# Local attention's tap products divided by parity of key tiles, with wider collecting and placing matmuls

### What does this kernel compute?

```python
def layer0(x, w_qkv, w_kg, b_kg, alpha, beta, w_proj):
    qkv = jnp.einsum('oc,bchw->bohw', w_qkv, x)
    q, k_, v = jnp.split(qkv, 3, axis=1)
    q_flat = q.reshape(B, h, d, L)
    k_patch = _extract_patches(k_, 3, 1).reshape(B, h, d, k2, L)
    v_patch = _extract_patches(v, 3, 1).reshape(B, h, d, k2, L)
    logits = jnp.einsum('bhdl,bhdkl->bhkl', q_flat, k_patch)
    attn = jax.nn.softmax(logits, axis=2)
    attn_out = jnp.einsum('bhkl,bhdkl->bhdl', attn, v_patch)
    kernel = jnp.einsum('hkc,bhcl->bhkl', w_kg_g, qkv.reshape(B, h, 3 * C // h, L)) + b_kg
    conv_out = jnp.einsum('bhkl,bhdkl->bhdl', kernel, v_patch)
    return jnp.einsum('oc,bchw->bohw', w_proj, alpha * conv_out + beta * attn_out)

x = x + layer0(_gn(x), ...)
x = x + modulated_deformable_conv(_gn(x), w_off, b_off, w)
```

### What was edited?

The two halves of a chunk's products are now the odd and the even key tiles, so that each bank holds eight query rows against tiles of one parity. VectorE writes both halves of a head into one E buffer of 128 x 1024, arranged so that the rows of one class of taps (`OWN` or `BORDER`) lie at an even distance; four such buffers replace the eight. One matmul then collects, or places, a class of taps for all eight rows of the chunk, instead of four rows. The logits' bank is no longer zeroed first; a tile outside the image is replaced by a product with zeros. `ext` comes once for each chunk, and `sel` of a chunk comes after `ext` of the next. The softmax's mixing chain loses two instructions: the multiplication by alpha's counterpart is fused, and the last subtraction writes bfloat16 itself.

```diff
-NE_BUF = 8
+NE_BUF = 4
...
     def scores(b, c):
-        for bank in range(2):
-            while bank == 1 and c + 1 < NCH and (b, c + 1) not in have_kv:
+        for par in (ODD, EVEN):
+            while par == EVEN and c + 1 < NCH and (b, c + 1) not in have_kv:
                 yield IDLE
             for hp in range(2):
-                yield ("s", b, c, bank, hp)
-            yield IDLE
-            yield ("ext", b, c, bank)
+                yield ("s", b, c, par, hp)
+        yield IDLE
+        yield ("ext", b, c)
+        have_logits.add((b, c))
...
-        while c > 0 and (b, c - 1) not in have_x1:
+        while c > 0 and (b, c - 1) not in have_x1 or c + 1 < NCH and (b, c + 1) not in have_logits:
             yield IDLE
         for hp in range(2):
-            for bank in range(2):
-                yield ("sel", b, c, bank, hp)
+            for of in (OWN, BORDER):
+                yield ("sel", b, c, of, hp)
...
-TILES = (((1, 1, 5, 0), (2, 3, 7, 4)), ((-1, 0, 1, 0), (0, 0, 3, 1), (3, 5, 8, 4), (4, 7, 8, 7)))
+ODD, EVEN = 0, 1
+TILES = (((-1, 0, 1), (1, 1, 5), (3, 5, 8)), ((0, 0, 3), (2, 3, 7), (4, 7, 8)))
...
-PLACES = ((1, 4, 1), (0, 4, 3))
-ROWS = (((2, 2, 1), (1, 2, 3)), ((0, 6, 1), (0, 5, 2)))
-def columns(ap, four, r):
-    first, outer, inner = four
-    return bass.AP(ap.tensor, ap.offset + W * first + r, [ap.ap[0], (W * outer, 2), (W * inner, 2), (3, (W + 2 - r) // 3)])
+def columns(ap, r):
+    return bass.AP(ap.tensor, ap.offset + r, [ap.ap[0], (2 * W, 4), (W, 2), (3, (W + 2 - r) // 3)])
+def paired_columns(ap, of, r):
+    return bass.AP(ap.tensor, ap.offset + 2 * W * of + r, [ap.ap[0], (4 * W, 4), (W, 2), (3, (W + 2 - r) // 3)])
+def two_rows(ap, first, outer, inner):
+    return bass.AP(ap.tensor, ap.offset + W * first, [ap.ap[0], (W * outer, 2), (W * inner, 2), (1, 2 * W)])
+FOR_TAPS = {ODD: (2, 8, 2), EVEN: (0, 8, 6)}
+BY_TILE = {OWN: (0, 4, 10), BORDER: (8, 4, -6)}
...
-        s_band = sb("s_band", [P, 2, CH], BF16)
+        s_band = sb("s_band", [P, 3, 2 * W], BF16)
-        E = [sb(f"E{i}", [P, CH]) for i in range(NE_BUF)]
+        E = [sb(f"E{i}", [P, 2 * CH]) for i in range(NE_BUF)]
...
                 elif kind == "s":
+                            if 0 <= 4 * c + t < 4 * NCH:
+                                mm = e.matmul(to, k_view(g + t // 4)[part, hp, P * (t % 4):P * (t % 4) + P],
+                                              QB[g % 2][part, hp, W * lo:W * hi], start=True, stop=True)
+                            else:
+                                mm = e.matmul(to, s_zero[part, :], s_band[part, 0, 0:W], start=True, stop=True)
...
                 elif kind == "ext":
-                        e.matmul(BK[banks.place["lg", g]][:, :], s_zero[:, :], s_band[:, 0, :], start=True, stop=False)
-                    e.wait_ge(*freed(("s", g, bank, 3)))
+                    e.wait_ge(*freed(("s", g, EVEN, 3)))
                     for of in (OWN, BORDER):
                         for r in range(3):
                             for h in range(4):
-                                mm = e.matmul(columns(BK[banks.place["lg", g]][32 * h:32 * h + 32, :], ROWS[bank][of], r),
-                                              s_selx[:, 2 * r + of, :],
-                                              columns(E[prods.place["s", g, bank, h]][:, :], PLACES[of], r),
-                                              start=False, stop=(bank == 1 and of == BORDER and r == 2))
+                                mm = e.matmul(columns(BK[banks.place["lg", g]][32 * h:32 * h + 32, :], r), s_selx[:, 2 * r + of, :],
+                                              paired_columns(E[prods.place["s", g, h]][:, :], of, r),
+                                              start=(of == OWN and r == 0), stop=(of == BORDER and r == 2))
...
                 elif kind == "sel":
-                    for of in (OWN, BORDER):
-                        for r in range(3):
-                            for h in heads:
-                                use = ("sel", g, bank, h)
-                                mm = e.matmul(columns(BK[banks.place[use]][:, :], PLACES[of], r),
-                                              s_selp[32 * h:32 * h + 32, 2 * r + of, :],
-                                              columns(CT[32 * h:32 * h + 32, :], ROWS[bank][of], r), start=True, stop=True)
+                    for r in range(3):
+                        for h in heads:
+                            use = ("sel", g, of, h)
+                            mm = e.matmul(columns(BK[banks.place[use]][:, :], r), s_selp[32 * h:32 * h + 32, 2 * r + of, :],
+                                          columns(CT[32 * h:32 * h + 32, :], r), start=True, stop=True)
...
-            def banded(use, bank, lo, hi):
+            def banded(use, to, band):
...
-                if use[0] == "s" and lo > 0:
-                    e.memset(unit_of[:, 0:W * lo], 0.0)
-                if use[0] == "s" and hi < RO:
-                    e.memset(unit_of[:, W * hi:CH], 0.0)
-                e.tensor_tensor(unit_of[:, at], BK[banks.place[use]][:, at], s_band[:, bank, at], ALU.mult).then_inc(freed(use)[0], 1)
+                e.tensor_tensor(two_rows(E[prods.place[use[0], use[1], use[3]]][:, :], *to), two_rows(BK[banks.place[use]][:, :], 0, 4, 2), band,
+                                ALU.mult).then_inc(freed(use)[0], 1)
...
-                    e.tensor_scalar(sm[:, 1, :], sm[:, 2, :], s_al[:, 1:2], None, ALU.mult).then_inc(soft, 1)
-                    e.tensor_tensor(by_head(sd), by_head(se), each(sm[:, 1, :]), ALU.mult).then_inc(soft, 1)
+                    e.scalar_tensor_tensor(by_head(sd), by_head(se), s_al[:, 1:2], each(sm[:, 2, :]), ALU.mult, ALU.mult).then_inc(soft, 1)
...
-                    e.tensor_tensor(by_head(sk), by_head(se), CB[:, :, 9:18], ALU.subtract).then_inc(soft, 1)
-                    e.tensor_copy(CB[:, :, 18:27], by_head(sk)).then_inc(soft, 1)
+                    e.tensor_tensor(CB[:, :, 18:27], by_head(se), CB[:, :, 9:18], ALU.subtract).then_inc(soft, 1)
```

More of the change, by code:

```diff
@@ L87, in order_of_steps @@
     IDLE = ("idle",)
-    have_kv, have_x1 = set(), set()
+    have_kv, have_logits, have_x1 = set(), set(), set()
     offsets_run = [False]
@@ L295, in rotations @@
         elif kind in ("s", "sel"):
-            bank, hp = s[3:]
+            half, hp = s[3:]
             for h in (2 * hp, 2 * hp + 1):
-                banks.take((kind, g, bank, h))
-                prods.take((kind, g, bank, h))
-                banks.give((kind, g, bank, h))
+                banks.take((kind, g, half, h))
+                if half == 0:
+                    prods.take((kind, g, h))
+                banks.give((kind, g, half, h))
         elif kind == "ext":
-            if s[3] == 0:
-                banks.take(("lg", g))
+            banks.take(("lg", g))
             for h in range(4):
-                prods.give(("s", g, s[3], h))
+                prods.give(("s", g, h))
         elif kind == "lg.out":
@@ L319, in rotations @@
             banks.give(("pv", g, hp))
-            for bank in range(2):
-                for h in (2 * hp, 2 * hp + 1):
-                    prods.give(("sel", g, bank, h))
+            for h in (2 * hp, 2 * hp + 1):
+                prods.give(("sel", g, h))
         elif kind == "proj":
@@ L335, in rotations @@
                     banks.give(("tp", g, i))
-                    prods.take(("tt", g, i))
+                for n in range(2):
+                    prods.take(("tt", g, n))
                 banks.take(("om", g))
@@ L339, in rotations @@
             banks.give(("om", g))
-            for i in range(3):
-                prods.give(("tt", g, i))
+            for n in range(2):
+                prods.give(("tt", g, n))
         elif kind == "ot":
@@ L507, in build @@
         bcast = sem("bcast")
-        SOFT, WTS, NRM = 11, 19, 5
+        SOFT, WTS, NRM = 9, 19, 5
         def filled(use):
@@ L528, in need_prod @@
             if before[0] == "s":
-                e.wait_ge(logit, 2 * before[1] + before[2] + 1)
+                e.wait_ge(logit, before[1] + 1)
             elif before[0] == "sel":
-                e.wait_ge(*filled(("pv", before[1], before[3] // 2)))
+                e.wait_ge(*filled(("pv", before[1], before[2] // 2)))
             else:
@@ L552, in need_kv_slot @@
             if c >= 3:
-                e.wait_ge(*filled(("s", g - 2, 1, 3)))
+                e.wait_ge(*filled(("s", g - 2, EVEN, 3)))
             elif b > 0:
@@ L572, in need_rows, with rows_of @@
         def need_rows(e, k, g):
-            n = sum(v == k and key[0] == "tt" and key[1] <= g for key, v in prods.place.items())
+            n = sum(2 - key[2] for key, v in prods.place.items() if v == k and key[0] == "tt" and key[1] <= g)
             if n > 0:
                 e.wait_ge(d_t[k], 32 * n)
+        def rows_of(g, i):
+            return E[prods.place["tt", g, i // 2]][0:88, CH * (i % 2):CH * (i % 2 + 1)]
         def norm_parts(j, b):
@@ L761, in _ @@
```

(91 more changed lines are left out.)

26 lines of the change are left out of this document (12 added, 14 removed).

### Where does the old version spend its time?

One profiled execution on the slowest core, in us unless ns is written; L12 is line 12 of the kernel. 1 busy time (PEld: TensorE's weight loads), 2 busy tenths in 40 slices (PEclk: granted clock), 3 DMA queues, 4 the chain that ended last, 5 costly groups with the idle time before them and its releaser, 6 DMA issues. The chain is left out here.

```text
span 5422.9 us, 89537 instructions
## 1 busy us (share of the span) xinstructions
PE 5014.4 (92%) x31424; PEld 2780.2 (51%) x31424; DVE 4428.4 (82%) x11420; ACT 2217.0 (41%) x4646; POOL 2265.8 (42%) x2311
## 2 busy tenths in 40 slices
PE   7979998999999999999999999899998999988888
PEld 4545554555545555455554555545554455544433
DVE  5747888888887888878888788888888878888998
ACT  2233434344343443434434344343444434344554
POOL 0003444444353444444444344443444344344776
PEclk9989999999999999999999999999999999999999
DMA  4426778877788777977779777787777877789999
GB/s 161 141 88 227 263 238 303 299 252 257 239 321 283 257 249 244 333 265 244 252 253 341 242 252 258 265 315 248 267 241 278 316 249 258 233 305 335 387 396 353
DMA packets 493161, 1452.26 MB, mean 268 GB/s; under 512 B 47396, under 2 KB 117292, under 8 KB 492460
## 3 DMA queue, kind: packets, MB, share of 16 engines
q0 software_dynamic: 331776, 1208.11, 63.7%
q1 hardware_dynamic: 160940, 238.43, 12.4%
HBM read 1309.77 MB, written 136.59 MB: 267 GB/s over the span
## 5 line engine op out<-in xcount | busy, mean ns | idle before, releaser
L698 POOL DMA_INDIRECT G<-table,IDX x2304 | 2264.9, 983 | 3116.9 <-DVE V L1343 2342.4
L717 PE MATMUL ps<-VT,s_wconv 128*128 128x512 f32 x4608 | 2276.2, 618 | 59.8 <-DVE R L1124 59.0
L1343 DVE SCALAR_TENSOR_TENSOR V<-G,WT,V 128x256 f32<-128x256 f32 x4608 | 2020.7, 479 | 122.9 <-DVE V L1343 3.7
L1071 ACT ACTIVATE VT<-ps 128x512 f32<-128x512 f32 x1152 | 686.6, 596 | 2536.1 <-PE ps L928 2534.4
L717 PEld LDWEIGHTS ps<-VT,s_wconv 128*128 128x128 f32 x4608 | 823.1, 193 | 882.1 <-issue 827.2
L1336 DVE SCALAR_TENSOR_TENSOR V<-G,WT 128x256 f32<-128x256 f32 x2304 | 1008.1, 479 | 184.3 <-ACT G L1060 111.3
L928 PEld LDWEIGHTS ps<-s_ident,V 128*128 128x128 f32 x4608 | 574.5, 143 | 751.9 <-issue 748.7
L1096 DVE TENSOR_TENSOR E<-ps,s_band 128x512 f32<-128x512 f32 (+1 forms) x1024 | 644.8, 672 | 320.7 <-PE ps L831 185.1
L1060 ACT ACTIVATE G<-G,WT 128x256 f32<-128x256 f32 x1834 | 833.9, 499 | 115.3 <-DMA G<-table,IDX 114.9
L928 PE MATMUL ps<-s_ident,V 128*128 128x128 f32 x4608 | 707.5, 277 | 86.9 <-DVE V L1343 85.0
L755 PE MATMUL ps<-XN,s_wqk 128*128 128x512 f32 x1024 | 491.0, 605 | 14.5 <-ACT XN L973 9.7
(11 more groups left out here) (105 smaller groups left out, 2886.1 us busy)
## 6 DMA issues: line engine op xcount, KB each, us to landing
table<-E SPq DMA_DIRECT2D x384, 176.0 KB
G<-table,IDX POOLq DMA_INDIRECT x2304, 6.1
X<-in_x SPq DMA_DIRECT2D x64, 512.0 KB, 7.9
x<-X SPq DMA_DIRECT2D x64, 512.0 KB, 5.5
R<-x SPq DMA_DIRECT2D x64, 512.0 KB
out<-R SPq DMA_DIRECT2D x64, 512.0 KB, 5.8
G<-in_x SPq DMA_DIRECT2D x56, 512.0 KB, 3.7
s_wconv<-in_wconv SPq DMA_DIRECT2D x1, 2304.0 KB, 8.9
```

The costliest lines, as they stand in the source:

```text
L698: e.indirect_dma_start(G[a % NG][:, :], None, T[b % 2], bass.IndirectOffsetOnAxis(ap=IDX[b % 2][:, col:col + 1], axis=0)).then_inc(d_g[a % ...
L717: mm = e.matmul(CV[oh][:, :], s_wconv[:, h, t, oh * P:(oh + 1) * P], VT[U % 2][:, h, :], start=(t == 0 and h == 0), stop=(t == 8 and h == 1))
L1071: e.activation(VT[U % 2][:, :, 2 * P * pair:2 * P * (pair + 1)], BK[banks.place[use]][:, :].rearrange("p (h n) -> p h n", h=2), ACT.Copy). ...
L1343: e.scalar_tensor_tensor(vt[:, :], gt[:, q * C:(q + 1) * C], wt[:, col, q:q + 1], vt[:, :], ALU.mult, ALU.add).then_inc(lerp[q - 1], 1)
```

### How long did it take before?

| | |
|---|---|
| time, median of 3 | 5428.23 us (5418.97 to 5429.8) |
| the profiled execution | 5424.83 us, span 5422.9 us |
| granted TensorE clock, mean | 0.979 of full |
| PE busy | 5014.4 us (92%), 31424 instructions |
| PEld busy | 2780.2 us (51%) |
| DVE busy | 4428.4 us (82%), 11420 instructions |
| ACT busy | 2217.0 us (41%) |
| POOL busy | 2265.8 us (42%) |

### Faster or slower?

The edit cost 0.61% of the run time.

The changed kernel takes 5459.56 us (5456.04 to 5467.4) against 5428.58 us before: a ratio of 1.0061, 95% interval 1.005 to 1.0072. It is 0.6% slower, where 2.6% faster was forecast.

What follows compares the result with a forecast made beforehand. TensorE was taken to bound the kernel. Collecting (90 us), placing (64) and zeroing (24.3, less some 5) gave about 170 us saved, some 80% passed on: 5428 - 138 = 5290 us, range 5215 to 5400.

Steps and rivals of the forecast that it cites:

- If concurrent heads absorb the columns, a record costs about 37 ns: Collecting and placing matmuls: half the records at double columns save 1.4 us (90 us in all) and 1.0 us (64 us) per chunk.
- TensorE loses about 170 us: TensorE's total saving: 90 us from collecting, 64 us from placing, 24.3 us from zeroing, less some 5 us for its substitute.
- The zeroing: Matmul that zeroes the logits' bank: 24.3 us in all goes, and its edge substitute costs some 5 us.
- VectorE is second in line, so its 32 us count only in the waits: Softmax mixing chain on VectorE: an alpha multiply (17.1 us) and a cast (15.3 us) go, counting only where TensorE waits.
- edge bands that give time back: VectorE's edge bands, now full-width: they give back about 10 us of what VectorE loses.
- PE's waits for VectorE grow somewhat, and 80% of the saving is passed on: TensorE's waits for VectorE: some growth, so some 80% of the 170 us, 138 us, reaches the kernel's time.
- All of the next chunk's logits must be collected first: Before taps are placed: an ordering constraint listed against the gain, beside four large E buffers for eight; no size of its own.
- The rival that the prediction named: Stream-bound matmuls: only about 50 us go, one new 1.5 us wait per chunk costs 96 us; about 5475 us, slower 0.09.

### Why was the prediction wrong?

The forecast was 5290 us with a range of 5215 to 5400; measured were 5460. Two steps failed: the matmul time that wide matmuls save was put at 154 us and was about 3.5, and the wait that parity halves bring into every chunk had no term of its own, only the 20% of the saving that was held back. The main cause of the slowdown is this wait. With parity halves every class of taps draws on both halves of a chunk's products, so collecting, as the kernel is written, doesn't start until VectorE has written all eight masks, where it could start after four. Given to a kernel that has the rest of the new order and the shorter chain in the old layout, this wait alone took it from 0.9972 to 1.0092 of the time of the kernel before, 65 us. Joining the two collecting steps into one, which goes with it, took that to 1.0064, where the changed kernel stands (1.0061). Wait and joined step together are thus worth 50 us.

**If concurrent heads absorb the columns, a record costs about 37 ns: this step failed.** The prediction gave 1.4 us per chunk for collecting and 1.0 us for placing, 154 us in all. It read 33 ns a record from narrow matmuls and took that nearly for a price per matmul. It was a price for 84 to 88 columns. In the changed kernel 48 wide records take 2.94 us from start to the next instruction's start, 61 ns each, and 12 wide placing ones take 0.97 us from start to the next matmul's start, 81 ns each, against 41 ns for narrow (24 in 0.98 us):

```profile
1884.49 1.04 PE L845 MATMUL ps<-ACX,s_selp 32*128 32x176 bf16 x12
1885.46 1.98 PE L734 MATMUL ps<-VT,s_wconv 128*128 128x512 f32 x4
```

By busy time collecting gained 12.6 us and placing 8.2 us, 21 in place of 154. Even these are hardly the width's: splitting the wide matmuls again in the changed kernel gave back only 3.5 us of busy time and cost some 9 us in all, hardly clear of the noise.

The Trainium skill's page "TensorE: Matmul & The Clock Gate", section "Back-to-back issue gap", has the spacing of isolated matmuls at 2.4 GHz grow with the columns, N / 2.4 + 2.5 ns, apart from their weight loads, which here come with every matmul; for 85 and 171 bfloat16 columns that is an estimate of 38 and 74 ns. The trace agrees in kind: 41 and 81 ns measured.

The same page of the Trainium skill, section "Part 3: Packing small matmuls", has matmuls in different row groups run at the same time. The trace of the placing matmuls, two heads in two row groups, doesn't show it. They take 0.47 ns a column (81 ns for 171), and bfloat16 transposes that use all 128 rows each take 0.45 (four of 128 columns in 0.23 us from start to the next matmul's start):

```profile
190.66 0.40 PE L832 MATMUL ps<-s_idb,CB 128*128 128x128 bf16 x4 [0.38 <-DVE CB L1248]
190.89 3.65 PE L772 MATMUL ps<-XN,s_wqk 128*128 128x512 f32 x8
```

Collecting, with heads in four column groups, is partly concurrent: 61 ns for a float32 record, where a float32 record of 512 columns takes 430 ns (1.72 us for the four of a contraction), or 143 ns for 171 columns.

**TensorE loses about 170 us: mis-sized with it.** TensorE's busy time fell by 37.7 us. The zeroing did go (24.3 us), and the products with zeros that replace it took 6.3 us where some 5 were booked. But the 37.7 us can't be read as the work that went: with the new order of steps alone, and every matmul as before, TensorE's busy time fell by 36.0 us (5014.4 to 4978.4), 24.7 of them in the convolution's contractions, which the change doesn't touch. In the changed kernel the value products, the same matmuls, rose from 256.4 to 281.6 us; in image 0 they ran at a granted clock of about 0.5 behind their waits, where it was 1.00 before.

**VectorE is second in line, so its 32 us count only in the waits: wrong in size.** With the shorter chain alone the kernel took 0.994 of the time before, 33 us less; VectorE's busy time fell by 32 us. On top of the new order it brought some 19 us (1.0007 to 0.9972). The prediction booked nothing for it, and 10 us for edge bands that give time back; in the changed kernel VectorE's busy time fell by 31.4 us, so the bands cost next to nothing. The changed kernel has the shorter chain too, so its loss would presumably be larger without it; that was not run.

**PE's waits for VectorE grow somewhat, and 80% of the saving is passed on: this is where the sign was lost.** With a saving of 38 us in place of 170, the prediction's own sum still gives 5428 - 30 = 5398 us, a gain. Ahead of collecting the waits grew from 14.5 to 77.1 us, 1.0 us more per chunk, and in the old-layout kernel that only gained the wait for all eight masks from 1.8 to 80.9 us. The waits ahead of the value products grew too (45.6 to 102.4 us), but they come with the new order, which costs nothing: with the order alone they are 129.4 us. The same holds in part for image 0, where the first residual add came 26.8 us later in the changed kernel. Its granted clock fell there from 1.00 to about 0.9, and with the order alone to 0.91 to 0.96. A chunk's period in image 0 was 33.4 us before, 37.5 with the order alone and with the wait added, 39.7 with the joined step, and 40.4 in the changed kernel. So the wait itself is paid for mostly beside the convolution, and the joined step in image 0. Beside the convolution the change saved 6.6 us over six images; the kernel with order and chain but without the parity layout saved 46.5 us there, and adding the wait took 61 us back.

**All of the next chunk's logits must be collected first: suspected, and free in all.** The new order as a whole cost nothing (1.0007, interval 0.9997 to 1.0017). Half of it cost 2.2%: the rule that placing waits for the next chunk's logits, with the first collecting step left between the score steps. The order and the layout have to be judged together. One part of the profile is the order's: every kernel with the rule is 13 to 30 us slower between the 97th and the 112th of the convolution's residual adds, where the last image's offsets run; which steps collide there was not isolated.

**The rival that the prediction named came near, in part by luck.** It said that if matmuls are stream-bound, about 50 us go and one new wait of 1.5 us per chunk costs 96 us, 5475 us in all. The matmuls do cost by columns, a wait of 1.0 us per chunk came, and the time was 5460. But it had no term for the shorter chain (19 to 33 us), nor the eight masks as the reason of the wait. Its chance of 0.09 was too low: two readings of the rows (is 33 ns a price per matmul or per column?) were left undecided. The timeline held a hint: a float32 record of 512 columns costs 430 ns, so one of 84 costs 71 ns at that rate, and at 33 ns the four column groups ran only about two at a time. Columns already set the price, and little was left to absorb twice as many.

What stays open: the paired layout, the four large buffers, the wide matmuls and the saved zeroing together come to 1.0061 against 1.0064, nothing that can be measured. Except for the width they were not tried one by one, and a gain of one may hide a loss of another. A joined collecting step without the wait for all eight masks was not run either, nor a parity kernel in which a head's collecting waits for that head's two masks alone.

### What carries over to other kernels?

Before a merger of matmuls is booked as a gain, compare the time of one with its columns in two forms of the same kind; if it goes by columns, the merger saves only its fixed part. Then ask what the merged instruction has to wait for: an operand that was ready by halves, and is now needed whole, turns an overlap with its producer into a wait in every round. And try the parts of a change by themselves: here a shorter chain worth 19 to 33 us was buried under a dependence that cost 50 to 65. A wait in a profile is not its cost: waits of 129.4 us ahead of the value products went with no loss, and a wait ahead of collecting that grew from 1.8 to 80.9 us cost 65.

### What did the runs show that was not expected?

- Two bfloat16 matmuls of 32 rows in different row groups, alternating, ran at 41 ns for 85 columns and at 81 ns for 171: as much per column (0.47 ns) as full-height bfloat16 transposes that follow one another (0.45 ns).
- Two small VectorE instructions fewer per chunk (267 and 239 ns, 64 times) made the kernel 33 us faster, as much as their own busy time, with VectorE at 82% and TensorE at 92%. The mean granted clock of TensorE went from 0.979 to 0.984, and its busy time for the same matmuls fell by 29.4 us.
- The rule that placing waits for the next chunk's logits cost 118 us or nothing, by where one collecting step stood. The first kernel had a granted clock of 0.972 in the mean, the one that lost nothing 0.982; of the 126 us between their spans 69 are busy time of TensorE for the same matmuls (5047.8 against 4978.4).
- Putting other work into the wait ahead of collecting, in the changed kernel, removed most of it (77.1 to 16.7 us) and made the kernel 1.2% slower (1.0061 to 1.018 of the kernel before).
